# Attention weights issued by ScalarE, instruction orders searched anew, idle transpositions before the first products

## The chip, the cores and the metric

One core of a Trainium2 chip runs the kernel. The metric is the device time of one execution in microseconds, the median of several runs. A core has TensorE (matrix products and transpositions), VectorE, ScalarE, GpSimd and SyncE; each runs its own list of instructions in order and waits on semaphores for the others.

## What is computed

x has 4 x 1024 rows of 512 values, all float32. The layer is attention, layer norm, a gated network, layer norm:

```
q = x @ Wq (16 heads of 32); k = x @ Wk, v = x @ Wv (one head of 32); rope on q and k, first 16 dims
scores = q k^T / sqrt(32), allowed where 0 <= i - j < 128
x1 = layernorm(x + softmax(scores) v @ Wo + bo)
gate = silu((x1 @ fp8(gate_w)) * gate_scale);  up = (x1 @ fp8(up_w)) * up_scale      (512 -> 1536)
out = layernorm(x1 + ((gate * up) @ fp8(down_w)) * down_scale)                        (1536 -> 512)
```

## The kernel before

The 4096 rows are cut into 16 groups of 256 (two tiles of 128). A float32 operand is split into a rounded part "hi" and a rest "lo"; products of the parts are added. A group goes through named steps, each of them a few instructions on one or more engines. A step of the same name on several engines is one operation and what evacuates it:

- XT transposes x; Q, KV are the projections (Q.0 rotated, Q.1 not); QA, QH rotate and split q on GpSimd and ScalarE; QP parks q in DRAM (8 DMAs), QS reads it back as q_stack (4 DMAs a tile) with heads and parts stacked over partitions; KH, KT split and transpose the keys into k_stack.
- S.a.r is the score product of tile a and heads 4r to 4r+3. ScalarE copies the scores to the previous tile's keys, VectorE merges those to the own tile's keys by a mask (the merge frees the PSUM banks) and takes the maximum. E is the exponential, R the reciprocal of its sum (VectorE), N the scaling (GpSimd), PT the transposition of the weights, PM on VectorE the masked copy ptc (1024 columns of float16). PV (L638) is the value product, 20 products with pt and then 20 with ptc; it waits for the last mask and uses the bank that held the keys and values of the next group, so it also waits until VectorE's KV has read them. O2, O3 split its output on ScalarE and VectorE, WO projects it, LN1, LNS, LN2 are the norm.
- X1T transposes x1; G.i and U.i are gate and up of chunk i of 12 (eight products each); A1 is tanh and its product, A2 the product with up, B the split of the hidden values (ScalarE and GpSimd), DN.i the down product. G.i waits for A2.(i-2). Y, YA, YS, YN end the group, ST stores.
- Once only: C.k loads one of 36 weight chunks, WE, W, WA, W on VectorE, ScalarE, VectorE and GpSimd round it to fp8 (WE the clip at L832, WA the grid step at L841); SW.n splits attention weight n (0 key, 1 value, 2 query, 3 output), ScalarE the hi part (L730), VectorE the lo part (L848); L loads weights and constants.

The order of the steps on each engine is given by tables in the kernel: FIRST for the first three groups, ORDER for the rest, where "S.0.1:1" is step S.0.1 of the group that is one behind the newest. In ORDER a group passes through four ages, so newest group's projections, the previous one's attention and two older ones' network stand beside each other. All loads are issued by SyncE: identity, x, row constants (pos), angles (turn), masks, scales, Wk, Wv, then Wq (L.2), chunks, and Wo (L.3). TensorE begins with a transposition of the scales, so it waits for these. VectorE makes the small inputs (masks, scales) ahead of its first table entry. One function holds the steps of each engine:

## Time and profile before

| | |
|---|---|
| median of 3 runs (lowest to highest) | 1088.1 us (1087.81 to 1092.25) |
| the profiled execution | 1089.82 us, span 1088.0 us |
| mean granted TensorE clock | 0.968 |
| TensorE, VectorE, ScalarE, GpSimd busy | 90%, 80%, 55%, 46% |
| DMA | 96.44 MB, 32.8% of 16 engines on the main queue |

The span is from the first to the last instruction of the profile. Busy shares are over the whole span; a product's duration includes its latency, so TensorE's share is high even where products follow each other with small gaps. The profiled execution is one execution, 1.7 us above the median.

### The profile page before, as it was taken

The page shows a single profiled execution, that of the slowest core. Times are in us where ns is not written, and L with a number is a line of the kernel's source. Part 1 is how long each engine was busy: PE and PEld are TensorE (multiplying, and loading weights), DVE is VectorE, ACT ScalarE, POOL GpSimd, SP SyncE. Part 2 cuts the span into 40 slices and gives each one's busy share as a digit, 9 for nine tenths or more (in the row PEclk, how much of TensorE's full clock was granted, in tenths as well). Part 3 has the DMA queues.
Part 4 walks back from the last instruction along what each step waited for, and adds up shares of the span by engine and source line. Part 5 has one row for each costly group of instructions (what it writes and reads, how often), then busy time and mean ns, then how long its engine had stood idle before and what let it go on. Part 6 is the DMA issues. An engine that isn't in the chain of part 4 may idle for free.

```text
span 1088.0 us, 22385 instructions
## 1 busy us (share of the span) xinstructions
PE 981.7 (90%) x7841; PEld 809.6 (74%) x7841; DVE 867.4 (80%) x1636; ACT 599.4 (55%) x1884; POOL 502.3 (46%) x701
## 2 busy tenths in 40 slices
PE   1456799999999999999999999999999999999896
PEld 0344577878787887878787887878787887878575
DVE  4499698969788896979788897979788897978663
ACT  3255474647464664747464564747364564747331
POOL 0446264454536364454536364454526354454522
PEclk9658899999999999999999999999999999999998
DMA  7754606160513316160513416150512416140100
GB/s 205 170 164 133 165 1 152 40 153 2 157 36 99 93 44 149 40 153 1 148 44 92 100 41 153 40 152 2 142 50 84 110 40 152 38 119 1 40 7 33
DMA packets 82208, 96.44 MB, mean 89 GB/s; under 512 B 11288, under 2 KB 62896, under 8 KB 78000
## 3 DMA queue, kind: packets, MB, share of 16 engines
q1 hardware_dynamic: 82096, 95.02, 32.8%
q8 instruction: 62, 1.02, 0.4%
q14 instruction: 50, 0.41, 0.1%
HBM read 69.82 MB, written 25.17 MB: 87 GB/s over the span
## 4 chain that ended last, share of the span: by engine, by line
PE 44%; DVE 39%; issue 10%; ACT 3%; DMA 1%; POOL 1%; SPq 1%; DVEq 0%; POOLq 0%; ACTq 0%
PE down L704 9%; PE gu L690 7%; PE gu L691 7%; DVE prob L902 6%; DVE ptc L922 5%; PE turned L657 4%; DVE mlp_tmp L970 3%; DVE pt L915 3%; PE turned L635 3%; DVE mlp_tmp L964 3%; PE turned L553 3%; PE turned L554 3%; PE turned L555 3%; PE pair L622 2%; DVE top L905 2%
## 5 line engine op out<-in xcount | busy, mean ns | idle before, releaser
L1086 POOL TENSOR_TENSOR hid_lo<-mlp_tmp,hid_hi 128x256 fp32r<-128x256 f32 x192 | 153.4, 800 | 187.8 <-ACT hid_hi L812 187.4
L779 ACT ACTIVATE prob<-prob,top 128x128 f32<-128x128 f32 x512 | 198.5, 395 | 23.4 <-DVE top L905 23.3
L1077 POOL TENSOR_TENSOR prob<-prob,recip 128x512 f32<-128x512 f32 x128 | 144.0, 1129 | 139.0 <-DVE recip L910 138.6
L690 PE MATMUL gu<-x1t_hi,gate_q 128*128 128x256 f16 x768 | 179.7, 274 | 17.7 <-DVE mlp_tmp L970 17.6
L690 PE MATMUL gu<-x1t_hi,up_q 128*128 128x256 f16 x768 | 179.4, 274 | 0.0
L691 PE MATMUL gu<-x1t_lo,gate_q 128*128 128x256 f16 x768 | 178.8, 273 | 0.0
L691 PE MATMUL gu<-x1t_lo,up_q 128*128 128x256 f16 x768 | 178.8, 273 | 0.0
L786 ACT ACTIVATE pt<-turned 128x512 f16<-128x512 f32 x128 | 75.8, 592 | 160.0 <-PE turned L635 160.0
L704 PE MATMUL down<-down_q,hid_hi 128*128 128x512 f32 x384 | 157.8, 411 | 0.3 <-POOL hid_lo L1086 0.3
L704 PE MATMUL down<-down_q,hid_lo 128*128 128x512 f32 x384 | 150.8, 393 | 0.0
L964 DVE SCALAR_TENSOR_TENSOR mlp_tmp<-mlp_tmp,gu 128x256 f32<-128x256 f32 x192 | 79.4, 414 | 51.1 <-ACT mlp_tmp L806 49.3
L773 ACT ACTIVATE prob<-pair,pos 128x512 f32<-128x512 f32 x128 | 87.6, 684 | 59.0 <-PE pair L622 58.8
L806 ACT ACTIVATE mlp_tmp<-gu,half_g 128x256 f32<-128x256 f32 x192 | 89.7, 467 | 47.1 <-PE gu L691 47.1
L690 PEld LDWEIGHTS gu<-x1t_hi,gate_q 128*128 128x128 bf16 x768 | 75.1, 98 | 48.9 <-DVE mlp_tmp L970 35.6
L902 DVE COPY_PREDICATED prob<-seen_q,pair 128x512 f32<-128x512 uint8 x128 | 92.9, 726 | 21.9 <-ACT prob L773 21.5
L922 DVE TENSOR_TENSOR ptc<-pt,seen_h 128x1024 f16<-128x1024 f16 x128 | 106.6, 862 | 0.6
L622 PE MATMUL pair<-k_stack,q_stack 128*128 128x256 f32 x512 | 92.1, 304 | 14.8 <-DVE prob L902 9.9
L779 ACT ACTIVATION_READ_ACCUMULATOR prob<-prob,top 128x1 f32 x512 | 99.3, 194 | 0.0
L915 DVE SCALAR_TENSOR_TENSOR pt<-turned,pt 128x512 f16<-128x512 f32 x128 | 87.4, 683 | 13.0 <-ACT pt L786 11.4
L812 ACT ACTIVATE hid_hi<-mlp_tmp 128x256 fp32r<-128x256 f32 x192 | 78.9, 412 | 30.8 <-DVE mlp_tmp L970 21.4
L970 DVE SCALAR_TENSOR_TENSOR mlp_tmp<-gu,half_gu,mlp_tmp 128x256 f32<-128x256 f32 x192 | 92.0, 479 | 4.2 <-POOL hid_lo L1086 1.2
L622 PEld LDWEIGHTS pair<-k_stack,q_stack 128*128 128x128 f32 x512 | 75.8, 199 | 24.3 <-DVE prob L902 11.7
(106 smaller groups left out, 2231.8 us busy)
## 6 DMA issues: line engine op xcount, KB each, us to landing
q_stack<-q_bounce SPq DMA_DIRECT2D x128, 256.0 KB, 6.2
q_bounce<-q_parts SPq DMA_DIRECT2D x128, 128.0 KB, 2.0
xin<-in_L_attn_x SPq DMA_DIRECT2D x16, 512.0 KB, 8.9
x<-in_L_attn_x SPq DMA_DIRECT2D x16, 512.0 KB, 3.8
out<-x SPq DMA_DIRECT2D x16, 512.0 KB, 2.8
turn<-const_ident SPq DMA_DIRECT2D x16, 384.0 KB, 10.4
stage<-in_L_ffn_gate_w SPq DMA_DIRECT2D x12, 256.0 KB, 4.9
stage<-in_L_ffn_up_w SPq DMA_DIRECT2D x12, 256.0 KB, 4.6
```

The lines of the kernel that those rows point to most:

```text
L622: last = nc.tensor.matmul(pair[:, n // 2, (n % 2) * 2 * P:(n % 2 + 1) * 2 * P], q_stack[:, a, HQ * r + n, :], keys, start=True, stop=True)
L690: nc.tensor.matmul(gu[:, i % 2, u, :], w[:, i, c, :], x1t_hi[:, c, :], start=(c == 0), stop=False)
L691: last = nc.tensor.matmul(gu[:, i % 2, u, :], w[:, i, c, :], x1t_lo[:, c, :], start=False, stop=(c == DC - 1))
L704: last = nc.tensor.matmul(down[:, a, :], part[:, i % HID, a * P:(a + 1) * P], down_q[:, i, :], start=(i == 0 and n == 0), stop=(i == IC - ...
L779: last = nc.scalar.activation(prob_of[a][:, h, :], prob_of[a][:, h, :], ACT.Exp, bias=top[:, h:h + 1], accum_out=total_of[a][:, h:h + 1])
L902: nc.vector.copy_predicated(p4, seen_q[:].unsqueeze(1).broadcast_to([P, HQ, P]), scores[:, :, 1, :]).then_inc(s_merged[0], 1)
L915: nc.vector.scalar_tensor_tensor(out=pt[:, r, 1, :, :].rearrange("p h n -> p (h n)"), in0=bank_c, scalar=P_SCALE, in1=pt[:, r, 0, :, :].re ...
L922: nc.vector.tensor_tensor(ptc[:, r, :, :, :].rearrange("p u h n -> p (u h) n"), pt[:, r, :, :, :].rearrange("p u h n -> p (u h) n"), seen_ ...
L964: nc.vector.scalar_tensor_tensor(out=silu_t[:, i % 2, :], in0=tanh_t[:, i % 2, :], scalar=1.0, in1=gu[:, i % 2, 0, :], op0=ALU.add, op1=AL ...
L970: nc.vector.scalar_tensor_tensor(out=hid_t[:, i % 2, :], in0=gu[:, i % 2, 1, :], scalar=half_gu[:, i:i + 1], in1=silu_t[:, i % 2, :], op0= ...
L1077: nc.gpsimd.tensor_tensor(p4, p4, recip_of[a][:, HQ * r:HQ * r + HQ].unsqueeze(2) .broadcast_to([P, HQ, P]), ALU.mult).then_inc(normalised ...
L1086: nc.gpsimd.tensor_tensor(hid_lo[:, i % HID, :], hid_t[:, i % 2, :], hid_hi[:, i % HID, :].bitcast(F32), ALU.subtract).then_inc(hid_split[ ...
```

## The change

- Wq, Wk and Wv are issued by ScalarE as its first three instructions, in this order. SyncE keeps the other loads; the identity comes behind x.
- The query weights are split in two halves of columns (SW.2 and SW.3, the output weights become SW.4); Q.0 waits for the first half, Q.1 for the second. SW.0, SW.1 and VectorE's small inputs (IN) become table entries.
- x has its own semaphore, so XT no longer waits for the row constants and angles.
- QS uses two DMAs of 64 partitions for a tile in place of four of 32; the DRAM buffer is laid out accordingly.
- PV becomes two steps: PV, the 20 products with pt, which waits for the last split (not the masks), and PW, the 20 with ptc.
- New steps Z.n on TensorE: eight transpositions of the identity into the down bank, read by nobody. One stands between XT.0 and XT.1, two before Q.0, four between KT and S.0.0 of the first group.
- All tables but SyncE's ORDER are new.

```diff
-WEIGHT_SCALE = (1.0, 1.0, SCALE, 1.0)
+WEIGHT_SCALE = (1.0, 1.0, SCALE, SCALE, 1.0)
...
 FIRST = {
     "tensor": """
-        XT.0:0 XT.1:0 Q.0:0 Q.1:0 KV:0 KT:0 S.0.0:0 S.0.1:0 S.0.2:0 PT.0.0:0 S.0.3:0 S.1.0:0 PT.0.1:0 S.1.1:0 XT.0:1
...
+        XT.0:0 Z.0:0 XT.1:0 Z.1:0 Z.2:0 Q.0:0 Q.1:0 KV:0 KT:0 Z.3:0 Z.4:0 Z.5:0 Z.6:0 S.0.0:0 S.0.1:0 S.0.2:0 PT.0.0:0 S.0.3:0 PT.0.1:0 S.1.0:0 S.1.1:0 PT.0.2:0
+        XT.0:1 S.1.2:0 S.1.3:0 XT.1:1 PT.0.3:0 KV:1 Q.0:1 PV.0:0 Q.1:1 PW.0:0 WO.0:0 PT.1.0:0 PT.1.1:0 KT:1 PT.1.2:0
...
     "scalar": """
-        SW.2:0 W.0:0 W.1:0 W.2:0 W.3:0 XT.0:0 XT.1:0 W.4:0 W.5:0 QH.0:0 QH.1:0 SW.3:0 W.6:0 KV:0 W.7:0 KH:0 KT:0 W.8:0
...
+        SW.0:0 SW.1:0 XT.0:0 SW.2:0 W.0:0 W.1:0 XT.1:0 SW.3:0 QH.1:0 QH.0:0 W.2:0 W.3:0 SW.4:0 W.4:0 W.5:0 KH:0 W.6:0
+        KT:0 W.7:0 W.8:0 KV:0 S.0.0:0 W.9:0 W.10:0 S.0.1:0 E.0.0:0 S.0.2:0 E.0.1:0 PT.0.0:0 E.0.2:0 S.0.3:0 W.11:0
...
     "vector": """
-        WE.0:0 WE.1:0 WA.0:0 WE.2:0 WA.1:0 WE.3:0 WA.2:0 XT.0:0 SW.2:0 XT.1:0 WE.4:0 WE.5:0 Q.0:0 Q.1:0 WA.3:0 WA.4:0
...
+        SW.0:0 SW.1:0 XT.0:0 WE.0:0 WE.1:0 WA.0:0 SW.2:0 XT.1:0 SW.3:0 WA.1:0 WE.2:0 Q.0:0 WA.2:0 Q.1:0 IN:0 WE.3:0
+        WA.3:0 WE.4:0 WA.4:0 SW.4:0 WE.5:0 WE.6:0 KV:0 KH:0 WA.5:0 WE.7:0 WA.6:0 WE.8:0 WE.9:0 WA.7:0 WA.8:0 S.0.0:0
+        WA.9:0 S.0.1:0 R.0.0:0 WE.10:0 S.0.2:0 WE.11:0 WA.10:0 R.0.1:0 PT.0.0:0 WE.12:0 PM.0.0:0 S.0.3:0 WA.11:0
...
     "sync": """
-        L.2:0 LD:0 C.3:0 C.1:0 C.0:0 C.2:0 C.4:0 C.6:0 C.9:0 C.5:0 C.7:0 C.10:0 L.3:0 C.12:0 QP.0:0 QP.1:0 C.8:0 QS:0
...
+        C.1:0 C.0:0 LD:0 C.2:0 L.3:0 C.6:0 C.5:0 C.4:0 C.3:0 C.7:0 C.9:0 QP.0:0 QP.1:0 C.10:0 C.8:0 QS:0 C.11:0 C.12:0
...
 ORDER = {
     "tensor": """
-        WO.0:2 DN.4:3 PT.1.0:2 U.7:3 G.8:3 PT.1.1:2 U.8:3 G.9:3 PT.1.2:2 DN.5:3 U.9:3 PT.1.3:2 G.10:3 KT:1 DN.6:3
-        U.10:3 PV.1:2 G.11:3 U.11:3 S.0.0:1 WO.1:2 S.0.1:1 DN.7:3 DN.8:3 DN.9:3 S.0.2:1 X1T.0:2 X1T.1:2 DN.10:3
-        S.0.3:1 DN.11:3 PT.0.0:1 G.0:2 U.0:2 XT.0:0 S.1.0:1 G.1:2 U.1:2 G.2:2 XT.1:0 S.1.1:1 U.2:2 G.3:2 U.3:2
-        PT.0.1:1 S.1.2:1 DN.0:2 G.4:2 U.4:2 G.5:2 U.5:2 PT.0.2:1 DN.1:2 S.1.3:1 DN.2:2 KV:0 PT.0.3:1 Q.0:0 Q.1:0 G.6:2
-        U.6:2 PV.0:1 G.7:2 DN.3:2
+        U.7:3 WO.0:2 KT:1 DN.4:3 PT.1.0:2 G.8:3 U.8:3 PT.1.1:2 DN.5:3 G.9:3 PT.1.2:2 DN.6:3 U.9:3 PT.1.3:2 G.10:3
+        U.10:3 PV.1:2 PW.1:2 G.11:3 S.0.0:1 WO.1:2 S.0.1:1 U.11:3 DN.7:3 X1T.0:2 DN.8:3 S.0.2:1 DN.9:3 X1T.1:2 DN.10:3
+        DN.11:3 S.0.3:1 G.0:2 U.0:2 G.1:2 U.1:2 S.1.0:1 PT.0.0:1 XT.0:0 G.2:2 U.2:2 DN.0:2 S.1.1:1 G.3:2 U.3:2 G.4:2
+        U.4:2 XT.1:0 PT.0.1:1 DN.1:2 DN.2:2 S.1.2:1 G.5:2 U.5:2 KV:0 PT.0.2:1 S.1.3:1 G.6:2 U.6:2 PT.0.3:1 DN.3:2
+        Q.0:0 Q.1:0 PV.0:1 PW.0:1 G.7:2
...
     "scalar": """
-        A1.6:2 O2.0:1 E.1.3:1 PT.1.0:1 B.5:2 A1.7:2 PT.1.1:1 B.6:2 A1.8:2 PT.1.2:1 PT.1.3:1 B.7:2 A1.9:2 KT:0 KV:0
-        B.8:2
...
+        PT.0.2:1 S.1.3:1 B.4:2 PT.0.3:1 E.1.1:1 A1.5:2 E.1.2:1 QH.0:0 QH.1:0 KH:0 O2.0:1 A1.6:2 B.5:2 A1.7:2 KV:0
+        E.1.3:1 B.6:2 PT.1.0:1 B.7:2 PT.1.1:1 A1.8:2 PT.1.2:1 PT.1.3:1 A1.9:2 O2.1:1 KT:0 B.8:2 A1.10:2 S.0.0:0 B.9:2
...
     "vector": """
...
-        PT.0.3:1 PM.0.0:1 PM.0.1:1 Q.0:0 PM.0.2:1 PM.0.3:1 KV:0 R.1.2:1 A1.5:2 A2.5:2 Q.1:0 A1.6:2 O3.0:1 LN1.0:1
-        A2.6:2 LNS.0:1 KH:0 PT.1.0:1 A1.7:2 A2.7:2 R.1.3:1 PT.1.1:1 A1.8:2 PM.1.0:1
...
+        R.0.1:1 A1.1:2 S.1.0:1 A2.1:2 A1.2:2 YS.0:3 A2.2:2 XT.0:0 R.0.2:1 YS.1:3 PT.0.0:1 S.1.1:1 A1.3:2 A1.4:2 A2.3:2
+        XT.1:0 A2.4:2 R.0.3:1 YN.0:3 PT.0.1:1 YN.1:3 S.1.2:1 PM.0.0:1 PT.0.2:1 S.1.3:1 PT.0.3:1 PM.0.1:1 PM.0.2:1
+        PM.0.3:1 A1.5:2 Q.0:0 KV:0 A2.5:2 O3.0:1 Q.1:0 A1.6:2 R.1.0:1 A2.6:2 KH:0 A1.7:2 R.1.1:1 LN1.0:1 R.1.2:1
+        PT.1.0:1 A2.7:2 LNS.0:1 R.1.3:1 PT.1.1:1 PM.1.0:1 A1.8:2 PT.1.2:1 A2.8:2 PM.1.1:1
...
-ONCE = ("C", "L", "W", "WE", "WA", "SW")
+ONCE = ("Z", "C", "L", "W", "WE", "WA", "SW", "IN")
...
-        x_in = signal("x_in", 48)
+        x_in, t_in = signal("x_in", 16), signal("t_in", 32)
...
+        def query_half(w, c, half):
+
+            return w[:, c, half * 2 * P:(half + 1) * 2 * P].rearrange("p (d h) -> p d h", h=H)
+
+        def query_stage(c, half):
+            return wq_stage[:, c, :].rearrange("p (h d) -> p d h", h=H)[:, half * 2 * QE:(half + 1) * 2 * QE, :]
+
+        wq_halves = [[(query_half(wq_hi, c, half), query_half(wq_lo, c, half), query_stage(c, half)) for c in range(DC)]
+                     for half in range(2)]
         attention_weights = [[(wkv_hi[:, :, 0:HD], wkv_lo[:, :, 0:HD], wk_stage)], [(wkv_hi[:, :, HD:], wkv_lo[:, :, HD:], wv_stage)],
-                             wq_parts, [(wo_hi[:], wo_lo[:], wo_stage)]]
+                             wq_halves[0], wq_halves[1], [(wo_hi[:], wo_lo[:], wo_stage)]]
+        LOADED = (0, 1, 2, 2, 3)
...
                 sp.dma_start(xin[:], x_t[:, ts, :]).then_inc(x_in[0], 16)
-                sp.dma_start(pos[:, off % 2, :, :], rows_t[:, ts, :]).then_inc(x_in[0], 16)
+                if off == 0 and reg is None:
+                    sp.dma_start(ident[:], ident_d[:, 0:P]).then_inc(ident_in[0], 16)
...
-                    for u in range(4):
-                        sp.dma_start(q_stack[u * HD:(u + 1) * HD, a, :, :].bitcast(F32),
-                                     q_bounce[u % 2, a].rearrange("c e h n -> (c e) h n")).then_inc(stacked[a][0], 16)
+                    for u in range(2):
+                        sp.dma_start(q_stack[u * 2 * HD:(u + 1) * 2 * HD, a, :, :].bitcast(F32),
+                                     q_bounce[a].rearrange("v c e h n -> (v c e) h n")).then_inc(stacked[a][0], 16)
...
-            for n, (dst, src) in enumerate(((wk_stage, wk), (wv_stage, wv))):
-                sp.dma_start(dst, src.rearrange("(c p) n -> p c n", p=P)).then_inc(w_in[n][0], 16)
...
+                elif what == "Z":
+
+                    for c in range(8):
+                        nc.tensor.transpose(down[:, c // 4, c % 4 * P:(c % 4 + 1) * P], ident[:], ident[:])
...
-                        pe.wait_ge(w_lo[0], 3)
+                    if off == 0 and reg is None:
+                        pe.wait_ge(w_lo[0], 3 + a)
...
-                elif what == "PV":
-
-                    a, = args
-                    wait(pe, pt_masked, g, 4 * a + 4)
-                    if a == 0:
+                elif what in ("PV", "PW"):
+
+
+                    a, = args
+                    of = what == "PW"
+                    if of:
+                        wait(pe, pt_masked, g, 4 * a + 4)
+                    else:
+                        wait(pe, pt_split, g, 4 * a + 4)
+                    if of:
+
+                        pass
...
-                    terms = [(of, part, half) for of in range(2) for half in range(2) for part in range(PARTS - half)]
-                    for n, (of, part, half) in enumerate(terms):
+                    terms = [(part, half) for half in range(2) for part in range(PARTS - half)]
+                    for n, (part, half) in enumerate(terms):
                         v = vd_parts[:, here, part, :] if of else v_parts[:, prev, part, :]
                         for r in range(NQ):
                             probs = (ptc if of else pt)[:, r, half, :, :].rearrange("p h n -> p (h n)")
-                            last = nc.tensor.matmul(turned[r * HD:(r + 1) * HD, 1, :], v, probs, start=(n == 0),
-                                                    stop=(n == len(terms) - 1), tile_position=(0, r * HD))
-                    last.then_inc(pv_done[0], 1)
+                            last = nc.tensor.matmul(turned[r * HD:(r + 1) * HD, 1, :], v, probs, start=(not of and n == 0),
+                                                    stop=(of and n == len(terms) - 1), tile_position=(0, r * HD))
+                    if of:
+                        last.then_inc(pv_done[0], 1)
                 elif what == "WO":
                     a, = args
...
-            step(("SW", 0), (None, 0))
-            step(("SW", 1), (None, 0))
+            for n, (dst, src) in ((2, (wq_stage, wq)), (0, (wk_stage, wk)), (1, (wv_stage, wv))):
+                nc.scalar.dma_start(dst, src.rearrange("(c p) n -> p c n", p=P)).then_inc(w_in[n][0], 16)
...
+                elif what == "IN":
+                    dve.wait_ge(seen_in[0], 16 * 2)
+                    nc.vector.tensor_copy(seen_q[:], mask_in).then_inc(seen_done[0], 1)
...
```

## Rows read from the trace of the kernel before

**Rows 1.** stretches: length, busy us of PE, PEld, DVE, ACT, POOL, PEclk, DMA share, GB/s.

```profile
49.00:87.00 38.00, 22.41 (x95) 19.46 (x96) 32.28 (x57) 22.82 (x74) 14.13 (x16) 0.52 0.60 169
87.00:120.00 33.00, 19.58 (x157) 12.46 (x155) 25.47 (x42) 12.57 (x34) 20.25 (x28) 0.90 0.61 160
120.00:160.00 40.00, 36.45 (x289) 29.95 (x288) 36.97 (x69) 29.12 (x95) 18.37 (x19) 0.92 0.18 52
160.00:958.00 798.00, 776.62 (x6369) 645.76 (x6367) 664.06 (x1264) 463.25 (x1494) 383.26 (x538) 1.00 0.32 86
958.00:1088.00 130.00, 113.78 (x866) 90.42 (x862) 86.16 (x167) 55.21 (x165) 52.19 (x75) 0.97 0.15 41
```

**Rows 2.** the chain of waits, PV products of the first and last steady group: start, us, what.

```profile
177.09 2.27 PE turned L657 x40
...
975.23 2.27 PE turned L657 x40
```

**Rows 3.** busy time by stretches, the first 12 us.

```profile
0.00:4.00 4.00, 0.00 (x0) 0.00 (x0) 0.00 (x0) 1.28 (x1) 1.29 (x9) 1.00 0.42 121
4.00:8.00 4.00, 0.00 (x0) 0.00 (x0) 0.00 (x0) 0.00 (x0) 0.00 (x0) 1.00 0.94 225
8.00:12.00 4.00, 1.31 (x5) 0.89 (x5) 1.29 (x7) 0.62 (x2) 0.00 (x0) 1.00 1.02 342
```

**Rows 4.** the chain of waits, start of the kernel.

```profile
5.65 7.42 DMA prob<-in_L_attn_Wq
...
13.16 3.95 ACT wq_hi L730 x4
...
43.17 6.27 DMA q_stack<-q_bounce
```

**Rows 5.** timeline of TensorE in the ramp: start, us, line, operation, [idle before <-releaser].

```profile
26.24 0.55 PE L601 MATMUL pair<-xt_hi,wq_hi 128*128 128x256 f32 x1 [3.27 <-DVE xt_lo L854]
...
33.10 0.28 PE L601 MATMUL pair<-xt_hi,wq_hi 128*128 128x256 f32 x1
...
33.21 0.28 PE L602 MATMUL pair<-xt_hi,wq_lo 128*128 128x256 f32 x1
...
49.57 1.20 PE L622 MATMUL pair<-k_stack,q_stack 128*128 128x256 f32 x4 [3.88 <-DMA q_stack<-q_bounce]
...
73.11 1.09 PE L573 MATMUL turned<-ident,xin 128*128 128x128 f32 x4 [1.50 <-DVE xt_lo L854]
...
73.99 1.06 PE L635 MATMUL turned<-ident,prob 128*128 128x128 f32 x4
```

**Rows 6.** VectorE in the ramp, timeline, then groups by line (busy, mean ns).

```profile
31.67 0.69 DVE L886 TENSOR_TENSOR q_cos<-pair,turn 128x512 f32<-128x512 f32 x1 [4.91 <-PE pair L603]
...
46.07 2.69 DVE L848 SCALAR_TENSOR_TENSOR wo_lo<-prob,wo_hi 128x2048 fp32r<-128x2048 f32 x1
...
L841 DVE SCALAR_TENSOR_TENSOR grid<-far,near 128x512 bf16<-128x512 fp8e4 x36 | 29.7, 833 | 2.6 <-ACT far L724 1.3 <-POOL up_q L1032 0.9 <-DVE near L832 0.4
...
L832 DVE TENSOR_SCALAR near<-stage 128x512 fp8e4<-128x512 f32 x36 | 21.2, 609 | 7.6 <-DMA stage<-in_L_ffn_gate_w 4.5 <-DMA stage<-in_L_ffn_down_w 3.1
```

**Rows 7.** timeline of TensorE in a steady group.

```profile
345.33 0.28 PE L690 MATMUL gu<-x1t_hi,gate_q 128*128 128x256 f16 x1 [1.28 <-DVE mlp_tmp L970]
...
395.68 0.36 PE L601 MATMUL pair<-xt_hi,wq_hi 128*128 128x256 f32 x1 [0.30 <-DVE prob L902]
```

**Rows 8.** timeline of VectorE in a steady group; the last is a group by line.

```profile
396.77 1.28 DVE L922 TENSOR_TENSOR ptc<-pt,seen_h 128x1024 f16<-128x1024 f16 x2
...
399.11 0.69 DVE L886 TENSOR_TENSOR q_cos<-pair,turn 128x512 f32<-128x512 f32 x1 [1.05 <-issue]
...
400.31 2.36 DVE L922 TENSOR_TENSOR ptc<-pt,seen_h 128x1024 f16<-128x1024 f16 x2
...
L964 DVE SCALAR_TENSOR_TENSOR mlp_tmp<-mlp_tmp,gu 128x256 f32<-128x256 f32 x192 | 79.4, 414 | 51.1 <-ACT mlp_tmp L806 49.3
```

**Rows 9.** timeline of TensorE in the drain.

```profile
1013.67 1.79 PE L657 MATMUL turned<-pt,v_parts 128*32 128x512 f16 x20 [4.04 <-DVE ptc L922]
```

135 lines of the change are left out of this document (61 added, 74 removed).

## The prediction, made before the result was known

> **What bounds the kernel now.** I read the busy time by stretches first, because one share for the whole run hides three stages. Three stretches matter [rows 1]: a ramp to 160 us, in which TensorE works 22.4 of 38 us, then 19.6 of 33, then 36.5 of 40; a steady part of 798 us; and a drain of 130 us with 113.8 us of TensorE work. The reader is to see that TensorE is idle for only 798 - 776.6 = 21.4 us in the steady part, while VectorE is busy 83% of it. The chain of waits gives the beat: the value products that stand once in each group start at 177.09 and at 975.23, 13 groups apart, so one group takes 61.39 us [rows 2]. TensorE is therefore idle 21.4 / 13 = 1.65 us of each group, and no order of the same work can go below 59.7 us a group. Each tenth of a microsecond of this counts thirteen times; a microsecond in the ramp or the drain counts once.
>
> **The profiled execution.** It took 1089.8 us with a span of 1088.0; the median of the runs shown is 1088.1, so it lies 1.7 above it. The sum is made against 1089.8 and then set against the median.
>
> **Start: up to the first score product.** Before, Wq was issued as the eleventh DMA of SyncE at 5.65 us and landed 7.42 us later, at 13.07; ScalarE then rounded all of it in 3.95 us [rows 4]. The first query product ran at 26.24 [rows 5]. Now Wq, Wk and Wv are issued by ScalarE at once. The bytes don't vanish: 121, 225 and 342 GB/s over three stretches of 4 us are 0.48, 0.90 and 1.37 MB [rows 3]. Identity, x, row constants, angles and mask that TensorE or VectorE wait for are 1.14 MB; if as much of the weights is mixed in among them, 2.2 MB must pass, which is 8 + (2.2 - 1.38) / 0.342 = 10.4 us. If they pass first, TensorE starts near 8 as before. I take 10.4, and Wq is there at about the same time. From there: transposition and its rounding to 12.2, half of Wq on ScalarE 2.0 (half of 3.95; up to 3.95 if a half costs as much as the whole), two chunk roundings on ScalarE 1.2, and the same half on VectorE, behind two clips and one grid step [rows 6], to about 18; the second x half then gives a first query product at about 18.9. That is 7.3 us earlier than 26.24.
>
> The query half that is needed first took 5.4 us from 26.24 to VectorE's first rotation at 31.67 [rows 5, 6], while a product started each 0.11 us at the higher clock (33.10 and 33.21) [rows 5]. 24 products are 2.7 us at that pace. Three batches of idle transpositions stand ahead of it, so I take the fast pace and put the rotation at 22.2 (VectorE still rounds the second half of Wq before it). The old way from rotation to score product was 49.57 - 31.67 = 17.9 us; the stacking DMAs are two instead of four per tile, and with the last of four issued at 43.17, 0.9 us of issuing goes [rows 4]. q_stack would be there at 22.2 + 17.0 = 39.2.
>
> Something else is late next: the key. VectorE has between rotation and key split three grid steps (3 x 0.83), four clips (4 x 0.61), the rounding of Wo (2.69) [rows 6], a wait of 2.7 for a chunk rounding that stands behind QH.0 on ScalarE, and an estimated 5.0 of rotations, input copies and key work: 15.3 us, so the key transposition comes at 37.5 and ends at 38. Then four batches, 32 transpositions, stand between it and the first score product. Four took 0.88 us from 73.11 to 73.99 at the lower clock [rows 5], so 32 are 7.0 us there and 3.5 at the higher. TensorE has been idle for over 10 us by then and starts low; I take 5.0, the clock rising partway. The score product comes at 43 instead of 49.57: **-6.6 us** (bounds -8.1 and -4.6 from the clock, and -11 if the key came with q_stack and the batches were free). What the batches hide is the wait for q_stack, 3.88 us before [rows 5]; with the earlier stack this cover is gone, and they cost some 3 us on the path, given back in part by a few faster products.
>
> **Rest of the ramp.** The new order takes five clips and four grid steps (5 x 0.61 + 4 x 0.83 = 6.4 us) out of VectorE's queue between the first scores and the masks of the first tile and puts them later. VectorE was idle 5.7, 7.5 and 3.0 us of the three stretches [rows 1], so this is mostly a shift of its work, which has to be done before the ramp ends. I carry the 6.6 through and add 0.9: **-7.5 us**. Bounds: -3, if later waits take half, and -15, if half of the idle 16 us goes too.
>
> **Steady part.** Two stalls of TensorE show in a group. G.7 waits 1.28 us for VectorE's A2.5, and the query product waits 0.30 for the merge of S.1.3, with 0.2 of issue [rows 7]. First stall: VectorE rotates at 399.11; then stand two masks (2.36 us for two, beside GpSimd's work), the keys, A1.5 and A2.5, and G.7 follows 7.6 us after the rotation (345.33 plus a period) [rows 7, 8]. The new order moves all masks and A1.5 (0.41) ahead of the rotation; 2.8 us go from this stretch, more than the stall of 1.28. The price ahead of the rotation is one mask more and A1.5, 0.64 + 0.41 (two masks took 1.28 with GpSimd idle), against 1.05 us in which VectorE was idle there [rows 8]: level, no margin. If that cover is gone, PV.0 waits as well, since the same keys must leave its bank; it has 0.5 us of room. Second stall: S.1.3 is now followed by G.6, U.6, PT.0.3 and DN.3, 3.1 us of products, before the query product; merging takes 0.7 on ScalarE and 0.7 on VectorE, so it is hidden. A new stall: the key copy KT on ScalarE now stands behind O2.1, which needs PW.1; I get the copy 0.35 us after TensorE wants S.0.0. The split of PV in two buys nothing here, as PV did not wait in this part. Sum: -1.28 - 0.5 + 0.35 = -1.4. From S.0.3 to the rotation VectorE has no gap left in my reckoning (24 us in a row), so I give back 0.3: -1.1 a group, a period of 60.3, 13 x 1.1 = **-14.3 us**. Bounds: -21.4 (all idle gone) and, the other way, + 2.8 a group if every slow form on VectorE comes at once.
>
> **Drain.** The last group's value products waited 4.04 us for the masks, and started at the lower clock [rows 9]. With PV first, 1.1 us of products no longer wait: **-1 us** (bounds +3 and -4, since the order of everything else there changes too).
>
> Sum: 1089.8 - 7.5 - 14.3 - 1 = 1067.0; from the median, 1065.3. I predict 1066.
>
> **A rule on the idle transpositions.** What the rows show: TensorE ran at a mean of 0.52 of full clock through the first group's scores [rows 1], in which transpositions and products were mixed and short; no row shows transpositions alone. The Trainium skill, "TensorE: Matmul & The Clock Gate", Part 4 on the PE-mode transpose, says that the full clock doesn't engage for transpose-mode work, because it doesn't count as busy in the same way. By it the batches would warm nothing. That makes the second rival below.
>
> **Rivals.**
> - Idle gone altogether: period 59.7, ramp -12, drain -1: 1089.8 - 21.4 - 12 - 1 = 1055. For it: both stalls have a named cause that the order removes. Against: VectorE's margin is nil.
> - The batches don't raise the clock: 32 transpositions at 7.0 instead of 5.0, and the query half at 5.4 instead of 2.7, 4.7 us together: 1071.
> - Only the ramp gains, new stalls replace the old in the steady part: 1066 + 14.3 = 1080. For it: three queues are reordered and several waits have margins under 0.3 us.
> - **The other side: VectorE's queue sets the period.** Place: S.0.3 to the rotation, then keys and A2.5. Masks cost 1.18 instead of 0.64 each when GpSimd works beside them [rows 8], three of them 1.6 us, and the joined additions another 1.2. Then the rotation is 2.8 us late, PV.0 waits for the keys and G.7 for A2.5: 59.7 + 2.8 = 62.5 a group, +1.1 x 13 = +14.3, less 7.5 of the ramp: 1096.6, from the median 1095. It decides from a delay of 2.2 us a group on. Against it: GpSimd has nothing to do in the 5 us around the masks.
> - Gains and losses cancel (a period of 61, a ramp gain of 3 taken back in the drain): 1086.
>
> **Chances.** Forecast 0.42 (its own range 1059 to 1075), all idle gone 0.10, no clock 0.12, ramp only 0.13, cancel 0.09, VectorE 0.14. Half a per cent is about what a measurement of this kernel can tell from no change: 1082.7 to 1093.5. The ramp-only case gives 0.09 to faster and 0.04 to no change. Faster 0.73, same 0.13, slower 0.14. The range from 1054 to 1088 leaves out the VectorE case and little else.
>
> **What would show it.** Wq landed by about 10.4; first query product near 19, first score product near 43, the clock at full in both; no wait of G.7 on A2.5, a short wait of the score product on k_stack; value products 60.3 us apart. If they are over 61.4 apart, the steady step is wrong whatever the total; if TensorE's first transposition comes later than 11, the interleaving of Wq cost more than I reckoned; if products after the batches still start 0.2 us apart, the clock step is wrong.

## The result, and the profile after

The changed kernel took 1045.62 us in the median of four runs (1045.32 to 1046.80), the kernel before 1090.17 beside it on the same chip (four runs, 1087.81 to 1092.82). The ratio is 0.959, interval 0.956 to 0.962. The forecast of 1066 was 20 us too high and the time lies below the range, whose lower end was 1054. The sign and most dates of the start were right; but of the gain only half was forecast (24 of 44.5 us).

The stretches of the new kernel, with the columns of [rows 1], cut at the dates that answer to those of before (the first begins 0.6 us ahead of the first score product, as there):

```profile
43.10:81.10 38.00, 27.14 (x164) 22.91 (x166) 30.34 (x53) 23.29 (x78) 17.29 (x22) 0.69 0.58 160
...
120.00:150.00 30.00, 28.09 (x239) 22.63 (x238) 27.70 (x55) 22.74 (x79) 15.90 (x18) 1.00 0.18 54
150.00:919.00 769.00, 767.30 (x6323) 648.42 (x6321) 639.23 (x1263) 462.01 (x1487) 370.00 (x536) 1.00 0.33 89
919.00:1043.50 124.50, 113.51 (x900) 90.21 (x898) 84.24 (x172) 55.78 (x166) 53.17 (x77) 0.98 0.15 43
```

In the steady part TensorE is idle for 769 - 767.3 = 1.7 us; before it was 21.4 [rows 1]. The ramp is fuller too: in the 38 us from the first score product on TensorE is busy for 27.14 us against 22.41. Two dates cut the kernel in three, as they did before: the value products of the first and of the last steady group, 13 groups apart [rows 2]. The new kernel's, from the timeline of TensorE (start us, us, line, operation, idle before and its releaser):

```profile
11.04 0.27 PE L726 MATMUL gu<-ident,x 24*128 24x24 f32 x1 [11.04 <-DMA x<-in_L_ffn_up_scale]
11.24 1.11 PE L576 MATMUL turned<-ident,xin 128*128 128x128 f32 x4
12.15 1.91 PE L582 MATMUL down<-ident 128*128 128x128 f32 x8
...
19.55 0.36 PE L608 MATMUL pair<-xt_hi,wq_hi 128*128 128x256 f32 x1 [2.85 <-DVE xt_lo L885]
...
38.05 0.69 PE L616 MATMUL pair<-ident,k_part 128*128 128x128 f32 x2 [10.90 <-DVE k_part L908]
38.53 5.42 PE L582 MATMUL down<-ident 128*128 128x128 f32 x32
43.70 0.48 PE L629 MATMUL pair<-k_stack,q_stack 128*128 128x256 f32 x2
...
165.92 1.26 PE L672 MATMUL turned<-pt,v_parts 128*32 128x512 f16 x20
...
328.19 1.25 PE L672 MATMUL turned<-ptc,vd_parts 128*32 128x512 f16 x20
329.37 0.28 PE L706 MATMUL gu<-x1t_hi,gate_q 128*128 128x256 f16 x1
...
347.32 0.75 PE L629 MATMUL pair<-k_stack,q_stack 128*128 128x256 f32 x4
...
936.00 1.26 PE L672 MATMUL turned<-pt,v_parts 128*32 128x512 f16 x20
...
970.79 1.26 PE L672 MATMUL turned<-pt,v_parts 128*32 128x512 f16 x20 [0.48 <-DVE pt L946]
972.60 1.26 PE L672 MATMUL turned<-ptc,vd_parts 128*32 128x512 f16 x20 [0.54 <-DVE ptc L953]
```

The two value products stand at 165.92 and 936.00, so a group takes 770.08 / 13 = 59.24 us, where it took 61.39. The 44.5 us by which the span fell (1088.0 to 1043.5) are these:

| part | before | after | difference | forecast |
|---|---|---|---|---|
| ramp, up to the first steady value product | 177.09 | 165.92 | -11.2 | -7.5 |
| 13 steady groups | 798.1 | 770.1 | -28.1 | -14.3 |
| drain, from the last steady value product | 112.8 | 107.5 | -5.3 | -1 |

The dates of before are those of [rows 2]; the timeline of TensorE has both products 0.07 us earlier, which moves 0.07 from the ramp to the drain.

G.7's wait of 1.28 us [rows 7] is gone: its row at 329.37, right behind the value product of the first tile, names none. Nor does the score product at 347.32, which follows G.11, wait for the key, as I had reckoned. In the drain the wait of 4.04 us [rows 9] has become 0.48 and 0.54.

These dates carry some play: a second profiled execution of the same kernel (e12 below) has the first value product at 167.16 and the last at 937.24. The period agrees to the hundredth, the date of the ramp's end only to 1.24 us. The whole of the 1.24 is there at the first score product (44.93 there, 43.70 here); where it comes from stands below, with the batches.

### The profile page after: what moved, and what is told of

The parts are those of the page before. It is cut to its first block, busy times and chain, and to the rows that moved or that the text cites. A ratio compares the mean times of both kernels' runs of the same rounds, so it can differ in the third digit from the quotient of the medians.

```text
span 1043.5 us, 22443 instructions
## 1 busy us (share of the span) xinstructions
PE 979.5 (94%) x7897; PEld 818.9 (78%) x7897; DVE 834.8 (80%) x1640; ACT 598.8 (57%) x1888; POOL 487.2 (47%) x701
## 3 DMA queue, kind: packets, MB, share of 16 engines
q10 hardware_dynamic: 1584, 1.18, 0.4%
## 4 chain that ended last, share of the span: by engine, by line
PE 89%; DVE 5%; ACT 2%; issue 2%; DMA 1%; POOL 0%; SPq 0%; DVEq 0%; POOLq 0%; ACTq 0%
PE down L720 17%; PE gu L706 16%; PE gu L707 15%; PE turned L672 7%; PE pair L629 6%; PE turned L642 5%; PE turned L556 3%; PE pair L608 3%; PE turned L558 3%; PE turned L557 3%; PE pair L609 3%; PE pair L610 3%; PE turned L592 2%; PE turned L576 1%; PE turned L692 1%
## 5 line engine op out<-in xcount | busy, mean ns | idle before, releaser
L1103 POOL TENSOR_TENSOR hid_lo<-mlp_tmp,hid_hi 128x256 fp32r<-128x256 f32 x192 | 150.0, 785 | 230.4 <-ACT hid_hi L828 229.9
L1094 POOL TENSOR_TENSOR prob<-prob,recip 128x512 f32<-128x512 f32 x128 | 138.6, 1083 | 96.8 <-DVE recip L941 96.6
L720 PE MATMUL down<-down_q,hid_hi 128*128 128x512 f32 x384 | 163.2, 425 | 0.3 <-POOL hid_lo L1103 0.3
L629 PE MATMUL pair<-k_stack,q_stack 128*128 128x256 f32 x512 | 88.9, 297 | 7.7 <-DVE prob L933 7.7
L936 DVE TENSOR_REDUCE top<-prob 128x4 f32<-128x512 f32 x128 | 87.8, 686 | 4.4
```

Of the source, the lines that this page charges most:

```text
L629: last = nc.tensor.matmul(pair[:, n // 2, (n % 2) * 2 * P:(n % 2 + 1) * 2 * P], q_stack[:, a, HQ * r + n, :], keys, start=True, stop=True)
L720: last = nc.tensor.matmul(down[:, a, :], part[:, i % HID, a * P:(a + 1) * P], down_q[:, i, :], start=(i == 0 and n == 0), stop=(i == IC - ...
L936: nc.vector.tensor_reduce(top[:, HQ * r:HQ * r + HQ], p4, AX_X, ALU.max, negate=True).then_inc(max_done[0], 1)
L1094: nc.gpsimd.tensor_tensor(p4, p4, recip_of[a][:, HQ * r:HQ * r + HQ].unsqueeze(2) .broadcast_to([P, HQ, P]), ALU.mult).then_inc(normalised ...
L1103: nc.gpsimd.tensor_tensor(hid_lo[:, i % HID, :], hid_t[:, i % 2, :], hid_hi[:, i % HID, :].bitcast(F32), ALU.subtract).then_inc(hid_split[ ...
```

## The experiments

Below, "first" and "last" are the dates of the two value products, and the period is their distance over 13. An order is always that of one engine's list of steps.

**e1_new_steady: the new orders without the rest.** Is the steady part's gain in the order or in the split of the value product?

```diff
 before.py
-ORDER = {the lists of before}
+ORDER = {the lists of after, with PV where they have PV PW}
```

The ends of three lists of FIRST are longer by the few steps that the new ORDER expects to be done.

> The kernel before with the new steady orders of all engines (the value product in one piece, where PV and PW stand in a row) and its own ramp. Theory A, the steady order alone gives the steady gain: value products 59.2 us apart instead of 61.39, 13 x 2.15 = 28 us, plus some of the 5 us of the drain: 1057 to 1062. Theory B, the steady gain needs the split of PV or the other two changes of the start: the distance stays above 60.5 and the time above 1075.

Measured: 1071.12 us, ratio 0.982 (0.981 to 0.984). First 176.88, last 958.34: a period of 60.11, a drain of 109.6. The order alone gives 1.28 us a group and 3.2 in the drain, between the two expectations. TensorE's timeline shows what holds it above 59.24, a wait that the kernel before did not have:

```profile
176.88 1.26 PE L659 MATMUL turned<-pt,v_parts 128*32 128x512 f16 x20 [1.39 <-DVE ptc L924]
...
958.34 1.26 PE L659 MATMUL turned<-pt,v_parts 128*32 128x512 f16 x20 [0.86 <-DVE ptc L924]
```

**e5_masks_first: the new kernel without the split's effect.** Both halves of the value product wait for the masks, and all else stays.

```diff
-                    if of:
-                        wait(pe, pt_masked, g, 4 * a + 4)
-                    else:
-                        wait(pe, pt_split, g, 4 * a + 4)
+                    wait(pe, pt_masked, g, 4 * a + 4)
```

> The changed kernel, only that PV too waits for the last mask, as the undivided product did. Theory A, the split is part of the steady gain, because VectorE's order now lets the last mask of the second tile come while PV runs: the steady distance of the value products grows from 59.24 by 0.8 to 0.9 us (the wait of 0.86 us that the new order had with the undivided product), +11 us, and the drain by 1: about 1057 to 1058. Theory B, as predicted blind, the split buys nothing in the steady part and 1 us in the drain: 1046 to 1048.

Measured: 1062.3 us, 0.973 (0.971 to 0.975). First 168.40, last 949.85, period 60.11; the last one's row:

```profile
949.85 1.26 PE L669 MATMUL turned<-pt,v_parts 128*32 128x512 f16 x20 [0.86 <-DVE ptc L950]
```

The period is e1's to the hundredth, and so is the wait of 0.86. The split is worth 0.87 us a group in the new order, 11.3 us in 13 groups, some 2 in the drain and 1 to 2.5 in the ramp.

**e8_order_split: order and split together, in the kernel before.**

```diff
 before.py
-                elif what == "PV":
+                elif what in ("PV", "PW"):
...
-ORDER = {the lists of before}
+ORDER = {the lists of after}
```

The ends of FIRST's lists are as in e1, and PW stands behind PV there.

> The kernel before with the new steady orders and with the value product split, on its own ramp with its own loads. Theory A, order and split together are the whole steady gain: distance 59.2, 11 us less than the same kernel with the undivided product (1071.1): 1059 to 1061, and what remains to 1045.6, some 14 us, is the ramp. Theory B, the steady distance also needs something from the changed start or the two stacking DMAs: above 1065.

Measured: 1056.31 us, 0.968 (0.965 to 0.971). The first score product stays at 49.57 and the first value product of the first tile at 87.21, as before; the first steady one is at 175.68 and the last at:

```profile
945.74 0.40 PE L667 MATMUL turned<-pt,v_parts 128*32 128x512 f16 x4
```

That is a period of 59.24 and a drain of 107.6: the whole of the steady part's and the drain's gain. What the new ramp adds is 175.68 less 165.92 to 167.16, 8.5 to 9.8 us.

**e3_masks_ahead: the one stall that I had priced, alone.** All masks and A1.5 go ahead of the rotation, in the order of before; the reciprocal R.1.2 goes behind A2.5.

```diff
 before.py, ORDER
 vector
-PM.0.0:1 PM.0.1:1 Q.0:0 PM.0.2:1 PM.0.3:1 KV:0 R.1.2:1 A1.5:2 A2.5:2
+PM.0.0:1 PM.0.1:1 PM.0.2:1 PM.0.3:1 A1.5:2 Q.0:0 KV:0 A2.5:2 R.1.2:1
 scalar
-E.1.2:1 QH.0:0 QH.1:0 KH:0 A1.5:2
+E.1.2:1 A1.5:2 QH.0:0 QH.1:0 KH:0
```

> The kernel before with the masks PM.0.2, PM.0.3 and A1.5 ahead of the query rotation on VectorE, and A1.5 ahead of QH.0 on ScalarE; nothing else. Theory A: the wait of 1.28 us of G.7 goes, 13 x 1.3 = 17 us, 1073. Rival: the next wait in line takes its place (the query product's wait for the merge, or the value product's for the keys), and less than 5 us are left: 1085 or more.

Measured: 1073.5 us, 0.985 (0.983 to 0.986).

```profile
176.64 1.26 PE L658 MATMUL turned<-pt,v_parts 128*32 128x512 f16 x20
...
959.01 1.26 PE L658 MATMUL turned<-pt,v_parts 128*32 128x512 f16 x20
```

The period is 60.18, 1.21 less than before, where removing the stall of 1.28 was to give 1.28. Of the waits for mlp_tmp, 17.6 us in 16 times before, 1.3 us in 4 times are left in the whole run; that of the query product (0.3 a group) is unchanged.

**e2_masks_back: the same edit undone in the new kernel.**

```diff
 after.py, ORDER, vector
-PM.0.1:1 PM.0.2:1 PM.0.3:1 A1.5:2 Q.0:0 KV:0 A2.5:2
+PM.0.1:1 Q.0:0 PM.0.2:1 PM.0.3:1 KV:0 A1.5:2 A2.5:2
```

> The changed kernel with one edit of VectorE's steady order: the masks PM.0.2 and PM.0.3 and A1.5 stand behind the query rotation again. Theory A, that place was the whole steady gain: G.7 waits again, 1.3 to 2.2 us a group, +17 to +28 us, 1063 to 1074. Rival, the place is one of several and the new TensorE order has more room there (the product steps between Q.1 and G.7 are now two value products): under 0.5 us a group, below 1053.

Measured: 1103.99 us, 1.013 (1.011 to 1.015), slower than before and far outside both expectations. First 166.84, last 994.99: a mean period of 63.70 (single groups take 62.9 or 64.5). TensorE's waits in the whole run (releaser, us in total, times, longest):

```profile
PE gu L708 <- DVE mlp_tmp L1003: 25.6, 14, 2.0
PE turned L674 <- DVE kv_f L898: 21.2, 13, 1.6
```

The same three steps moved cost 4.46 us a group here and gave 1.21 in e3. In the new order the value product PV.0 stands right behind the query product Q.1, where G.6 and U.6, 16 products started 0.11 us apart, lay between before. With the masks back, VectorE's copy of the keys and A2.5 lie behind them. The two named waits make 3.6 us a group (25.6 + 21.2, over 13); the rest has no row.

**e15_masks_and_query: e3 and the query product's new place.** Do the parts of the order add up?

```diff
 e3_masks_ahead, ORDER, tensor
-KV:0 PT.0.3:1 Q.0:0 Q.1:0 G.6:2 U.6:2 PV.0:1
+KV:0 G.6:2 U.6:2 PT.0.3:1 Q.0:0 Q.1:0 PV.0:1
```

> The kernel before with masks and A1.5 ahead of the rotation (as in the run of 1073.5 us, 60.17 us a group), and G.6 and U.6 moved on TensorE from behind the query products to ahead of PT.0.3. Theory A, the query product's wait for the merge of S.1.3 goes and G.7 has just room enough: 0.4 to 0.6 us a group less, 59.6 to 59.8, 1066 to 1068. Rival, without those products between Q.1 and the value product the wait for the keys or that of G.7 on A2.5 comes back: 60.2 or more, 1073 or above.

Measured: 1097.07 us, 1.0065 (1.0045 to 1.0084), the rival's side and far beyond its 1073. First 176.27, last 981.14, period 61.91. VectorE's timeline shows the cause:

```profile
399.06 0.69 DVE L916 SCALAR_TENSOR_TENSOR pt<-turned,pt 128x512 f16<-128x512 f32 x1 [1.66 <-ACT pt L787]
399.66 2.49 DVE L923 TENSOR_TENSOR ptc<-pt,seen_h 128x1024 f16<-128x1024 f16 x4
402.40 0.69 DVE L887 TENSOR_TENSOR q_cos<-pair,turn 128x512 f32<-128x512 f32 x1
```

The transposition PT.0.3 is now later on TensorE, VectorE idles 1.66 us for what ScalarE makes of it, and all four masks pile up behind it; the rotation starts at 402.40 and TensorE pays:

```profile
342.46 1.26 PE L658 MATMUL turned<-pt,v_parts 128*32 128x512 f16 x20 [0.30 <-DVE kv_f L866]
...
346.48 0.28 PE L691 MATMUL gu<-x1t_hi,gate_q 128*128 128x256 f16 x1 [1.67 <-DVE mlp_tmp L971]
```

A move that takes away a wait of 0.3 costs 1.73 a group on its own. The new order also has the first mask, PM.0.0, ahead of PT.0.2 in VectorE's list; that this is what makes the move pay there is a likely reading, and was not tried alone. The order's gain is one of a whole list and not a sum of moves.

**e4_no_idle: the new kernel without any batch of idle transpositions.**

```diff
 after.py, FIRST, tensor
-XT.0:0 Z.0:0 XT.1:0 Z.1:0 Z.2:0 Q.0:0 Q.1:0 KV:0 KT:0 Z.3:0 Z.4:0 Z.5:0 Z.6:0 S.0.0:0
+XT.0:0 XT.1:0 Q.0:0 Q.1:0 KV:0 KT:0 S.0.0:0
```

> The changed kernel without any of the seven batches of idle transpositions. Theory A, they raise the clock and cost little: the query products run at half pace (+2.7 us) and the first scores at the lower clock, but the first score product no longer waits for four batches (-3 us if q_stack has landed by 41): within 3 us of 1045.6 either way. Rival, they do nothing for the clock but stand on the path: 2 to 4 us faster. Rival 2, they carry much of the ramp gain: over 1050.

Measured: 1047.6 us, 0.961 (0.959 to 0.962), an interval that overlaps with the new kernel's.

```profile
19.74 0.55 PE L609 MATMUL pair<-xt_hi,wq_hi 128*128 128x256 f32 x1 [4.54 <-DVE xt_lo L886]
20.09 0.41 PE L610 MATMUL pair<-xt_hi,wq_lo 128*128 128x256 f32 x1
20.30 0.41 PE L611 MATMUL pair<-xt_lo,wq_hi 128*128 128x256 f32 x1
...
45.22 1.19 PE L630 MATMUL pair<-k_stack,q_stack 128*128 128x256 f32 x4 [3.55 <-DMA q_stack<-q_bounce]
```

Without the batches the query products start 0.21 us apart at first, and 48 of them take 8.5 us; with them they take 5.7 in one execution of the new kernel and 7.1 in the other (e12). I go by these distances: the clock column gives 1.00 for this kernel's first 25 us, which products 0.21 us apart contradict. But the saving mostly ends in a wait: the score product comes at 45.22 against 43.70 and 44.93 in the two executions of the new kernel, and the first steady value product at 166.57 lies between that kernel's two (165.92, 167.16). The median is 1.4 to 2.0 us above the new kernel's two, which the intervals don't tell from nothing.

**e7_first_idle: only the three batches ahead of the query product.**

```diff
 after.py, FIRST, tensor
-KT:0 Z.3:0 Z.4:0 Z.5:0 Z.6:0 S.0.0:0
+KT:0 S.0.0:0
```

> The changed kernel without the last four of the seven batches of idle transpositions (those ahead of the first score product); the first three stay. Theory A, the first three carry the gain (query products at full pace, 2.8 us, against the kernel without any) and the last four cost as much on the path as they give: within 1 us of 1045.6, the first score product at about 42.3 and at half pace. Rival, the last four give the clock to the first scores: 1047 to 1048.

Measured: 1046.17 us, 0.958 (0.956 to 0.960); score product at 42.31, first 165.59, last 935.66. The chain of waits ahead of the score product:

```profile
34.20 7.98 DMA q_stack<-q_bounce
```

The score product is 1.4 us earlier without the 32 transpositions, as soon as q_stack is there, and the end is the same. The last four batches buy nothing that can be measured, and cost nothing.

**e6_weights_sync: Wq, Wk and Wv back on SyncE's queue.**

```diff
+                sp.dma_start(dst, src.rearrange("(c p) n -> p c n", p=P)).then_inc(w_in[n][0], 16)
...
-                nc.scalar.dma_start(dst, src.rearrange("(c p) n -> p c n", p=P)).then_inc(w_in[n][0], 16)
```

> The changed kernel with Wk, Wv and Wq issued by SyncE again, behind the scales, ahead of the chunks. Theory A, the place in the queue is the start's gain: Wq lands about 3 us later than now (behind x and the constants instead of among them, but still ahead of the chunks), the first score product comes 2 to 3 us later, and the ramp keeps that: 1048 to 1049. Rival, the first transposition waits for the last small input, which comes earlier when Wq doesn't mix with it (8 instead of 11 us), and that gives back what Wq loses: 1045 to 1047.

Measured: 1046.74 us, 0.959 (0.957 to 0.961); first 166.72, last 936.81.

```profile
8.09 1.11 PE L578 MATMUL turned<-ident,xin 128*128 128x128 f32 x4
...
19.25 0.55 PE L610 MATMUL pair<-xt_hi,wq_hi 128*128 128x256 f32 x1 [5.22 <-DVE xt_lo L885]
```

TensorE begins 3.15 us earlier than in the new kernel (8.09 against 11.24), so the bytes of Wq among the small inputs cost that much there. It then waits longer for VectorE, and the first query product comes when it did. There is no loss that can be told from the play of the dates. The queue that gave the change its name is worth about 1 us at most.

**e10_chunks_back: four chunks of the MLP's weights about where they stood.** So the ramp's gain is neither the queue nor, as far as can be told, the batches. It has two parts. 5.9 us (4.6 in e12) are there at the first score product. From it to the first tile's value product, 76.15, it is 32.45 us in both executions of the new kernel, and was 87.21 - 49.57 = 37.64: another 5.2. Behind that, up to the first steady value product, nothing is gained (89.8 us before and after). In the second part VectorE prepares fewer chunks. This run puts four pairs of these steps back ahead of the next group's keys, and two of ScalarE's roundings with them.

```diff
 after.py, FIRST, vector
-WA.14:0 KV:1 WE.15:0 ... WA.15:0 Q.0:1 WE.16:0 O3.0:0 WE.17:0 WE.18:0 WA.16:0 KH:1 Q.1:1 WA.17:0 ... WA.18:0
+WA.14:0 WE.15:0 WA.15:0 WE.16:0 WA.16:0 WE.17:0 WA.17:0 WE.18:0 WA.18:0 KV:1 ...
 scalar
+PT.0.3:0 W.16:0 W.17:0 W.18:0 E.1.2:0
```

> The changed kernel with four pairs of chunk steps (WE and WA 15 or 16 to 18, 4 x 1.4 = 5.8 us) moved back ahead of the last masks of the first tile on VectorE, about where the kernel before had them. Theory A, that these steps were put later is what shortens the stretch from the first score product to the first value product from 37.6 to 32.4 us: that stretch grows by 3 to 6 us, and since the same work is missing later, at the end of the ramp 1 to 3 us are left: 1047 to 1049. Rival, the stretch is short for other reasons (clock, the split of the query product): it grows by under 2 us and the total stays within 1 us.

Measured: 1053.0 us, 0.965 (0.962 to 0.966). The score product is where it was (43.91), and then:

```profile
79.61 1.84 PE L674 MATMUL turned<-pt,v_parts 128*32 128x512 f16 x20 [4.50 <-DVE kv_f L898]
...
173.05 1.26 PE L674 MATMUL turned<-pt,v_parts 128*32 128x512 f16 x20
```

In the new kernel the first value product stood at 76.15 (77.38 in e12), and it does not wait there. Last 943.15, period 59.24, so nothing of it is given back, where the expectation had 1 to 3 us left. Four pairs of steps a few places earlier cost 5.9 to 7.1 us at the ramp's end. It is no exact undoing (the kernel before had these pairs spread over more places), and it costs more than the 5.2 us of the stretch.

**e9_short_grid: less work for VectorE in the ramp.** The grid step does 64 of each 512 columns and the rest of the grid is zero, so most of the gate, up and down weights are left out of the computation.

```diff
-nc.vector.scalar_tensor_tensor(out=grid[:, k % FACTORS, :], in0=far[:, k % FACTORS, :], scalar=1.0,
+nc.vector.scalar_tensor_tensor(out=grid[:, k % FACTORS, 0:64], in0=far[:, k % FACTORS, 0:64], scalar=1.0,
```

> The changed kernel, with VectorE's grid step of the weight chunks (WA) done on 64 of 512 columns: most of the gate, up and down weights are zero, and 36 steps of VectorE cost 0.2 instead of 0.83 us, 22 us of its work less in the ramp. Theory A, VectorE's queue sets the ramp: the value products of the first steady group come 12 us or more earlier than 165.9, the total near 1032. Rival, chains of single waits (scores, exponentials, scaling, transposition) set the ramp, and VectorE only fills its gaps with chunk work: under 4 us.

Measured: 1041.45 us, 0.954 (0.952 to 0.955); first 161.18, last 930.94. The grid steps in the new kernel, then here (busy us, mean ns of one):

```profile
L857 DVE SCALAR_TENSOR_TENSOR grid<-far,near 128x512 bf16<-128x512 fp8e4 x36 | 28.3, 791 | 5.0 <-ACT far L740 4.6 <-DVE near L848 0.4
```

```profile
L857 DVE SCALAR_TENSOR_TENSOR grid<-far,near 128x64 bf16<-128x64 fp8e4 x36 | 11.8, 330 | 4.9 <-ACT far L740 4.5 <-DVE near L848 0.4
```

An eighth of the columns still takes 330 ns, so 16.5 us of VectorE's work are gone and not the 22 that I had expected. Only 4.7 to 6.0 of them come out at the end of the ramp, between the two expectations. In this ramp VectorE's order counts more than its amount of work: in e10 5.8 us of work, only moved, made 5.9 to 7.1.

**e11_early_x: the new start pushed further.** The transposition of the scales goes behind the query products, x and the halves of Wq ahead of the chunks, one idle activation of ScalarE brings its table early, and two batches stay.

```diff
-        eps = sb("eps", [P, 1])
+        eps, warm = sb("eps", [P, 1]), sb("warm", [P, 1])
...
+            nc.scalar.activation(warm[:], eps[:], ACT.Copy)
...
-XT.0:0 WE.0:0 WE.1:0 WA.0:0 SW.2:0 XT.1:0 SW.3:0 WA.1:0
+XT.0:0 SW.0:0 SW.1:0 SW.2:0 XT.1:0 WE.0:0 SW.3:0 WE.1:0 WA.0:0 WA.1:0
```

> A try for a better version, from the changed kernel: the scales' transposition stands behind the query products instead of first on TensorE (which now waits 11 us for the last small input), ScalarE and VectorE take x and both halves of Wq ahead of the chunk steps, ScalarE's table is loaded by a first idle activation, and of the idle transpositions only two batches ahead of the query product stay. Theory: query product at 15 to 17 instead of 19.6, first score product at 39 to 41, of which the ramp keeps most: 1041 to 1043. Rival: the key and q_stack come no earlier or VectorE's chunk work is only shifted behind, and nothing is left: 1045 to 1047.

Measured: 1047.23 us, 0.959 (0.957 to 0.961). The first query product comes at 15.99, the score product at 40.42 and the first steady value product at 163.77, 2.2 to 3.4 us ahead of the new kernel. The last is at 937.79: a period of 59.54, 0.30 above 59.24, with a steady part in which no step was touched. The gain of the start is eaten there.

**e12_after_again: the new kernel once more, beside it.**

> The changed kernel itself, on the same chip as the other runs of this call, as their base: 1045 to 1047.

Measured: 1046.16 us, 0.958 (0.956 to 0.960); first 167.16, last 937.24, period 59.24. So the 0.30 belongs to e11's kernel.

**e13_early_x_same_place and e14_pad: where the 0.30 comes from.** e13 is e11 with the idle activation written into a tile that was there. e14 is the new kernel with an unused tile of one float per partition where e11 had its own. In the built program the tile takes 32 bytes of each partition, and every tile allocated behind it lies 32 bytes further on; the weights, allocated ahead of it, stay where they were.

```diff
 e13, against e11
-            nc.scalar.activation(warm[:], eps[:], ACT.Copy)
+            nc.scalar.activation(top[:, 0:1], eps[:], ACT.Copy)
 e14, against after.py
-        eps = sb("eps", [P, 1])
+        eps, pad = sb("eps", [P, 1]), sb("pad", [P, 1])
```

> The earlier start again, but the idle first activation writes into a column of an existing tile instead of a new tile of 4 bytes a partition, so that all tiles lie where they lay in the changed kernel. Theory A, the new tile moved later ones and slowed the query products: a group takes 59.24 us again and the 2 to 3 us of the earlier start stay: 1042.5 to 1044. Rival, the steady beat depends on how the ramp ends: 59.5 again, 1047.

> The changed kernel with an unused tile of 4 bytes a partition added behind eps, and nothing else. Theory A, the places of the tiles behind it shift and query products start further apart: 59.5 us a group, +3 to +4 us, 1049 to 1050. Rival, the place doesn't matter: 1046.

Measured, e13: 1043.94 us, 0.957 (0.955 to 0.959), first 164.55, last at the first row below, period 59.24. Measured, e14: 1049.67 us, 0.963 (0.961 to 0.965), first 166.12, last at the second, period 59.54.

```profile
934.69 0.40 PE L677 MATMUL turned<-pt,v_parts 128*32 128x512 f16 x4
```

```profile
940.14 0.40 PE L672 MATMUL turned<-pt,v_parts 128*32 128x512 f16 x4
```

The unused tile puts the 0.30 us a group there and taking it out removes it. TensorE's groups by line, 230 to 930 us (count, busy us, mean ns of one), in the new kernel and then in e14:

```profile
L609 PE MATMUL pair<-xt_hi,wq_lo 128*128 128x256 f32 x192 | 53.1, 277 | 0.0
L608 PE MATMUL pair<-xt_hi,wq_hi 128*128 128x256 f32 x192 | 53.1, 276 | 0.0
```

```profile
L608 PE MATMUL pair<-xt_hi,wq_hi 128*128 128x256 f32 x192 | 54.1, 282 | 0.0
L609 PE MATMUL pair<-xt_hi,wq_lo 128*128 128x256 f32 x192 | 54.0, 281 | 0.0
```

Each of these products takes 5 ns more. With 48 a group that is 0.24 of the 0.30, if their starts are as much further apart as their durations are longer. e13 is 1.7 us below the new kernel by the medians, but the ratios' intervals overlap: it may be faster and is not shown to be.

## Why the prediction was right, and where it was wrong

**Right: the dates of the start.** First query product 18.9 forecast, 19.55 measured; rotation 22.2 and 22.72; key transposition 37.5 and 38.05; first score product 43 and 43.70. The 32 idle transpositions took 5.17 us (38.53 to 43.70) where 5.0 was taken. In the second execution, e12, the score product comes at 44.93, 2 us behind the forecast. The reasons that I gave were partly wrong. Wq landed 7.1 us after its issue at 0.72 and not at 10.4, but TensorE waited for the last of the small inputs and began its transpositions at 11.24, later than the 11 that I had named as a sign that the mixing of Wq costs more than reckoned; it cost 3.15 us there (e6), and none of it reached the first query product. That product's date has no part of the queue that can be measured. What is left is the new order, in which ScalarE rounds the first half of x at 12.39; before, it did so at 19.09, behind the whole of Wq and four chunk roundings. The rounding of Wq by halves and x's own semaphore changed with it, and no run separates the three.

```profile
12.39 0.60 ACT L753 ACTIVATE xt_hi<-turned 128x512 fp32r<-128x512 f32 x1 [1.75 <-PE turned L576]
```

One term missed without effect: q_stack was to be there at 39.2 and came at 42.3, since its last transfer was 7.98 us under way (e7; 6.27 before, [rows 4]). So the four batches stood 1.4 us on the path and not some 3. The outer bound of this step, -11, is also a slip: 39.2 less 49.57 is -10.4.

**Right: the batches raise the clock, and the rival that they don't is out.** TensorE worked at half clock, waited 10.90 us for the key, and then had nothing but the 32 idle transpositions up to 43.70. Two stretches of the new kernel that hold nothing else on TensorE, with the columns of [rows 1]:

```profile
38.60:42.00 3.40, 3.40 (x18) 3.40 (x17) 3.40 (x6) 1.57 (x4) 2.62 (x5) 0.50 1.05 224
42.20:43.70 1.50, 1.50 (x16) 1.50 (x15) 0.25 (x1) 0.00 (x0) 1.50 (x7) 1.00 1.14 246
```

The granted clock is 0.50 in the first (1.2 GHz) and 1.00 in the second (2.4 GHz). It rose during transpositions. The sentence of the Trainium skill that I had weighed ("TensorE: Matmul & The Clock Gate", Part 4 on the PE-mode transpose: the full clock doesn't engage for transpose-mode) doesn't hold for these float32 transpositions; the measurement decides. What I mis-sized is their worth. I gave the first three batches 2.7 us, between the first query product and VectorE's rotation. That stretch is 5.56 us without batches (19.74 to 25.30, e4) and 3.17 with them (19.55 to 22.72), but 4.68 in the second execution (19.39 to 24.07). There TensorE had waited 2.18 us behind the batches and its clock was low again when the query products ran; in the first execution it had waited 2.85 and was not. The first row is the new kernel's, the second e12's:

```profile
19.60:22.60 3.00, 3.00 (x26) 3.00 (x27) 2.85 (x6) 0.00 (x0) 0.00 (x0) 1.00 0.71 177
```

```profile
19.60:22.60 3.00, 3.00 (x15) 3.00 (x16) 2.64 (x6) 0.00 (x0) 0.00 (x0) 0.50 0.61 152
```

This is the play of the dates: the last query product ends 1.24 us later in e12 (26.68 against 25.44), and so do the score product and the end of the ramp. So the batches do not hold the clock reliably up to the products that they are for, and at the end of the kernel they gain nothing that can be told from this play (e4, e7).

**Right: the stall of G.7.** Its 1.28 us were to go with the masks ahead of the rotation; e3 did that alone and the period fell by 1.21. And VectorE's queue as the other side is a true danger: e2, with the masks behind the rotation, and e15, with four masks in a heap, both came out slower than before, by waits on the very steps that the rival named (the keys for PV.0, A2.5 for G.7). In the new kernel TensorE has neither of these waits in the steady part.

**Wrong: "no order of the same work can go below 59.7 us a group".** It was the step that closed the range at the wrong end. I took TensorE's idle time for all that it loses. But the same instructions that made it busy for 776.62 / 13 = 59.74 us a group now take 59.24 from start to start, all idle time included. So at least 0.5 us of a group's "busy" time before was loss that the profile does not set apart. One piece of it can be read at G.7. From the start of the 20 value products with ptc to G.7 it was 2.53 us before,

```profile
342.80 1.25 PE L657 MATMUL turned<-ptc,vd_parts 128*32 128x512 f16 x20
345.33 0.28 PE L690 MATMUL gu<-x1t_hi,gate_q 128*128 128x256 f16 x1 [1.28 <-DVE mlp_tmp L970]
```

and is 1.18 now (328.19 to 329.37): 1.35 less, where the row names 1.28 of idle time. A product's duration includes its latency, so the end of the last product before a wait covers part of the wait. Where the rest of the 0.5 lay stays open. The Trainium skill, "Perfetto Trace Analysis", Identifying the Most-Contended Engine, warns that the busy share of TensorE is no measure of how close a kernel is to its limit, because matmuls are pipelined. On that this case agrees, by those 0.5 us.

**Wrong: "the split of PV in two buys nothing here".** I judged it on the order of before, in which the value product waits for no mask. In the new order the last mask comes later than the product wants it, by 0.86 us in each group (e1, e5), and the split hides just that: 0.87 x 13 = 11.3 us. This is the largest part of the steady part's miss of 13.8; the order alone gave 16.6 (1.28 x 13) against the forecast's 14.3. The term was missing because I priced two parts of one change each against the old kernel.

**Wrong: two small losses.** The key's stall of 0.35 and the 0.3 given back for VectorE did not come. The score product of 347.32 starts 0.27 after the last product of G.11, and VectorE's timeline has five gaps of 0.36 to 2.11 between 389 and 403 us. With these two at nothing and the split hidden by itself, 1.28 + 0.5 are the 1.78 of a group that I had named; 2.15 were gained. The remaining 0.37 I can't put to a row. e3 gives 1.21 of the 2.15 and the split in its order 0.87, but e15 shows that the moves don't add up, so this is a ledger and no proof.

**Wrong: what the ramp carries on.** I carried 6.6 + 0.9; it was 11.2 in one execution and 9.9 in the other. The 6.4 us of chunk work that leave the stretch ahead of the first tile's masks I called "mostly a shift". Of the gain, 5.9 us (4.6) stood at the score product, close to the 6.6; the stretch behind it gave 5.2 where I had 0.9, and nothing was lost later. Putting back four such pairs costs 5.9 to 7.1 us (e10) and none of it comes back. They stood before steps for which TensorE waits (the keys, 4.50 us in e10), and were moved behind them to where VectorE had room. That VectorE's total counts for less (e9: 4.7 to 6.0 of 16.5 us) fits. TensorE's own order changed in this stretch too, and was not tried alone. The gain was in the rows that I had, as VectorE's idle 5.7, 7.5 and 3.0 us; I kept it only as the bound of -15.

**Wrong: the drain.** I gave it 1 us, which was the length of the products that would no longer wait, and not the wait of 4.04 itself. It is 5.3: 3.2 from the order (e1), which brings the masks forward, and 2.1 from the split (e5 against the new kernel, e8 has both).

In sum the steady part's gain was 13.8 us too small, the ramp's 3.7 and the drain's 4.3, 21.8 together. Against the forecast it is 20.4, since 1066 lies 1.0 below the sum of 1067.0 and the profiled execution of the new kernel 0.3 below its median. The rival nearest to what came is the one in which all idle time goes (1055, a chance of 0.10): its ramp of -12 and its period of 59.7 were each closer than the forecast's, and the period was still too long, by the false floor above. That only the ramp gains, that gains and losses cancel, and that VectorE sets the period are out.

## What to carry to other kernels

Price the parts of one change on each other and not one by one on the kernel before: a part that buys nothing there can be what lets another one pay. Don't take an engine's idle time for all that an order can gain; put start-to-start distances beside it, and leave the fast end of the range open. In a ramp, ask of each step that prepares something for later which step waits behind it in its queue: here, where it stood was worth more than how long it took.

## What was not expected of the hardware

A tile of one float per partition that nothing uses lengthened the 128x256 query products from 276 to 282 ns and each group by 0.30 us, 3.5 to 4 us of the kernel (e14), and its removal took this back (e13). The tiles behind it lie 32 bytes further on. Of what the query products read, the weights stayed and the transposed x moved. Whether it is that address was not tried; whoever compares two kernels that differ in their tiles should look at the mean of an unchanged product first.

The granted clock rose from 0.50 to full while TensorE ran idle float32 transpositions alone. In two executions of the same kernel it then stayed high through a wait of 2.85 us in one and fell again in the other, whose wait was 2.18; that is the whole 1.24 us by which their ramps differ.
